# Queries and keys of an attention layer kept in one stack of interleaved pairs, its parts copied into slots on chip

## The chip, the cores and the metric

The kernel runs on one core of a Trainium2 chip. The metric is device time in microseconds (us) from launch to end, the median of several runs. The engines are TensorE (PE, its weight loads shown as PEld), VectorE (DVE), ScalarE (ACT), GpSimd (POOL) and SyncE (SP), which issues most of the transfers; ACT issues a few too.

## What is computed

A transformer layer in float32: 16 sequences of 256 tokens, 128 features, 16 heads of 8 features.

```python
qkv = target @ w_qkv
scores = einsum('bhqd,bhkd->bhqk', q, k) / sqrt(8)      # causal
x1 = layernorm(x + layernorm(softmax(scores) @ v @ w_proj + b_proj + x))
# mixture of 14 experts, the best 2 for each token
x2 = layernorm(x1 + clip(x1 + w0 * out0 + w1 * out1, -100, 100))
```

## The kernel before

**Stages.** The attention of the 16 sequences, the router and the scatter of token rows to `sorted_rows` run as one software pipeline from the start to about 300 us of the profiled span. Then a table of tiles is worked out, 77 tiles of 128 rows go through the experts, and a final stage gathers and normalises. Only the first stage is touched by the change.

**The loop.** `run` calls each engine's `body(t, r, lap)` for `t` = 0 to 21, with `r = t % 4`; each body has eight steps `u`. Iteration `t` projects and stacks sequence `t`, finds the row maxima of sequence `t-2`, computes the scores of `t-3` and `t-4`, and finishes the norms, the router and the scatter of `t-5` and `t-6`. Every engine executes its own list in order, and semaphores hold the lists together.

**Stacks.** So that bf16 products give near-float32 scores, the projected queries and keys (`projected(t)`, in PSUM, 256 query columns and then 256 key columns) are split in three bf16 parts: `part_h` = bf16(value) by ACT (line 786), `rest` = value - `part_h` by DVE (line 963), `part_m` = bf16(rest) by ACT (line 795), `part_l` = rest - `part_m` by POOL (line 707). Each has 4 buffers. A head's contraction has 64 rows: six groups of 8 rows hold parts (h, h, m, h, l, m of the queries against h, m, h, l, h, m of the keys), and rows 6 and 7 of each 8 hold the row's shift and ones. `q_stack` and `k_stack` hold 8 pairs of heads for each of 4 sequences. Each of twelve transfers for a sequence (`q_stack[n:P:HD, r]` or `k_stack[n:P:HD, r]` from a part, 64 KB, 512-byte rows) puts one part in one group of rows; SP issues them, with two of constants before, in the order h, m, l, each behind a wait for its part (lines 501 to 520). For `t` < 2 (`early`) ACT issues most of those for the keys (lines 792 to 803). All count on `stacked[r]`; `stack_count` is 14 transfers.

**Who reads them.** `maxima(t, r, i)` on PE (line 1333) runs in iteration `t+2` of a sequence in six units; each fills the PSUM pair `M`, adds the mask (line 1339), and may start only when DVE's `reduce(i)` (line 1014) has emptied `M` of the unit before. `scores` (line 1300) runs an iteration later. At `u == 7` the maxima are turned, negated and sent into the stack by two small transfers (line 526).

**DVE's order in an iteration.** `reduce(0)`, aggregation, `reduce(1)`, `yg`, `reduce(2)`, `ys`, `split(t)` (the `rest` of this iteration's sequence), `reduce(3)` with nothing in between, `bn_stats` and `bn_aggr` of `ys` (lines 1093 and 1098), `reduce(4)`, half of the heads' normalisation, `reduce(5)`, the other half, then a wait for the router's product and `dve.max` (line 1113), `y`, and `measure_y` of the next iteration. The row centres that POOL works out from line 1098 go to ACT (line 820), PE and back to line 1113. In iterations 0 and 1 `split` stands in other company: `fold_ident`, `split`, `masks_below` (lines 950, 951), `keep_values`, `numbers` (line 939 is its first operation), a memset, and then the copy of the third sequence's transposed input (line 1000), for which PE waits before its third projection (line 1385). PE does that projection ahead of the first `maxima`.

## Time and profile before

| what | value |
|---|---|
| median of 3 runs | 457.07 us (456.77 to 459.35) |
| profiled execution | span of 498.4 us |
| busy share of the span | PE 74%, PEld 54%, DVE 62%, ACT 56%, POOL 60% |
| mean granted TensorE clock | 0.893 of full speed |
| transfers | 72974 packets, 44.02 MB, mean 88 GB/s |

The profiled execution is one run with the hardware profiler on, and its span is longer than the runs that were timed. A line number in the profile is a line of the kernel before. In the timeline view each row gives the start and the length of an instruction or of several alike, and in brackets how long its engine had been idle before it and who released it. The program's names for tiles that share memory can be those of the owner: `diag` stands for the parts, for `xT` and for `v_aug`, and `both` for `seen`.

### The profile page before, as it was taken

The numbers are of one execution on the slowest core, as the hardware profiler recorded it, in microseconds if no ns is written. First come the engines' busy times: TensorE is split into PE (matmuls) and PEld (weight loads), VectorE is DVE, ScalarE is ACT, GpSimd is POOL, SyncE is SP. The second block draws the span as 40 slices with busy tenths as digits, with TensorE's granted clock in tenths as the row PEclk, the third lists the DMA queues.
The fourth block names the chain that finished last, engine by engine and source line by source line (L and its number), as shares of the span: only waits on it lengthen the run. The fifth ranks groups of instructions, "written<-read, shape, count | busy, mean of one in ns | idle before, by whom it ended". The sixth has DMA issues, their size and how long they took to land. (4 is left out here: it accounts for less than half of the span.)

```text
span 498.4 us, 12846 instructions
## 1 busy us (share of the span) xinstructions
PE 368.3 (74%) x4156; PEld 267.3 (54%) x4156; DVE 309.7 (62%) x963; ACT 278.8 (56%) x685; POOL 300.3 (60%) x480
## 2 busy tenths in 40 slices
PE   5466988978898797879787773178778768777870
PEld 4244555555565555555554442167667758666670
DVE  6635688767677777787777553545545555442286
ACT  2116666675776577567755742256666657643054
POOL 7403546776678667667865887526556555566271
PEclk9559999998999899999998985578899898898995
DMA  5422343334324433442311300322222222220663
GB/s 139 103 56 77 79 115 96 96 96 117 89 81 111 120 88 87 109 115 75 105 38 50 68 23 16 112 71 75 72 76 75 77 78 79 70 84 7 185 217 106
DMA packets 72974, 44.02 MB, mean 88 GB/s; under 512 B 13233, under 2 KB 68931, under 8 KB 72796
## 3 DMA queue, kind: packets, MB, share of 16 engines
q1 hardware_dynamic: 66650, 33.11, 25.2%
q0 software_dynamic: 4640, 9.36, 5.7%
q10 hardware_dynamic: 1618, 0.73, 0.6%
q8 instruction: 34, 0.56, 0.5%
q14 instruction: 32, 0.26, 0.2%
HBM read 18.54 MB, written 12.36 MB: 62 GB/s over the span
## 5 line engine op out<-in xcount | busy, mean ns | idle before, releaser
L1014 DVE TENSOR_REDUCE row_max<-M 128x4 f32<-128x1024 f32 (+1 forms) x96 | 117.2, 1221 | 45.7 <-PE M L1339 34.9
L775 ACT ACTIVATE probs<-S 128x768 f32<-128x768 f32 x128 | 102.4, 817 | 48.9 <-PE S L1308 32.1
L730 POOL DMA_INDIRECT results<-tile_rows x77 | 77.9, 1012 | 61.9 <-DVE tile_rows L1208 42.4
L695 POOL DMA_INDIRECT sorted_rows<-x,row_no x64 | 65.5, 1024 | 34.2 <-DVE row_no L1046 22.6
L1333 PE MATMUL M<-k_stack,q_stack 64*128 64x128 bf16 (+1 forms) x512 | 40.3, 260 | 45.1 <-DVE row_max L1014 42.6
L871 ACT ACTIVATE hT<-S,probs 128x128 f32<-128x128 f32 x154 | 51.8, 380 | 28.9 <-PE S L1527 17.8
L1534 PE MATMUL M<-probs,hT 128*128 128x128 f32 x308 | 54.1, 303 | 10.0 <-DVE tile_rows L1208 7.0
L668 POOL TENSOR_SCALAR_AFFINE_SELECT probs<-probs 128x256 f32<-128x256 f32 x128 | 49.3, 409 | 18.7 <-ACT probs L775 18.4
L1527 PE MATMUL S<-rows_t,probs 128*128 128x128 f32 x308 | 54.7, 307 | 6.7 <-ACT hT L871 5.3
L1199 DVE COPY probs<-experts 128x642 f32 x77 | 44.3, 577 | 24.2 <-DVE tile_rows L1208 12.6
L1358 PE MATMUL O<-probs,diag 128*32 128x256 f32 (+1 forms) x1024 | 56.0, 338 | 0.7 <-DVE row_chosen L1059 0.7
L1534 PEld LDWEIGHTS M<-probs,hT 128*128 128x128 f32 x308 | 46.1, 214 | 12.6 <-issue 11.4
L1527 PEld LDWEIGHTS S<-rows_t,probs 128*128 128x128 f32 x308 | 47.4, 220 | 8.2 <-issue 8.2
L1333 PEld LDWEIGHTS M<-k_stack,q_stack 64*128 64x128 bf16 x512 | 16.0, 98 | 64.7 <-DVE row_max L1014 60.1
L1208 DVE TENSOR_TENSOR tile_rows<-M,probs 128x128 f32<-128x128 f32 x77 | 21.8, 284 | 43.3 <-PE M L1534 23.3
L1300 PE MATMUL S<-q_stack,k_stack 64*128 64x256 bf16 (+1 forms) x512 | 43.5, 251 | 0.4 <-ACT probs L775 0.4
L707 POOL TENSOR_TENSOR diag<-rest,diag 128x512 bf16<-128x512 f32 x16 | 18.5, 1154 | 34.8 <-ACT diag L795 28.5
L1358 PEld LDWEIGHTS O<-probs,diag 128*32 128x32 f32 x1024 | 27.1, 110 | 21.2 <-issue 7.1
L1339 PE MATMUL M<-ident_fold,mask_m 64*128 64x128 bf16 (+1 forms) x384 | 31.9, 247 | 0.0
L881 ACT ACTIVATE diag<-ident,wgt 128x128 f32<-128x128 f32 x64 | 26.5, 414 | 0.0
L1300 PEld LDWEIGHTS S<-q_stack,k_stack 64*128 64x128 bf16 x512 | 16.1, 95 | 18.2 <-issue 15.6
L1113 DVE MAX8 top_v_all<-M 128x8 f32<-128x14 f32 x32 | 4.2, 171 | 34.6 <-PE M L1402 34.6
(218 smaller groups left out, 721.7 us busy)
## 6 DMA issues: line engine op xcount, KB each, us to landing
q_stack<-diag SPq DMA_DIRECT2D x96, 64.0 KB
k_stack<-diag SPq DMA_DIRECT2D x85, 64.0 KB
tile_rows<-sorted_rows SPq DMA_DIRECT2D x77, 64.5 KB
experts<-in_L_ffn_w_dram SPq DMA_DIRECT2D x28, 128.0 KB
xin<-in_L_attn_target_dram SPq DMA_DIRECT2D x16, 128.0 KB, 3.2
xres<-in_L_attn_target_dram SPq DMA_DIRECT2D x16, 128.0 KB, 4.3
out_dram<-probs SPq DMA_DIRECT2D x8, 256.0 KB, 2.3
q_stack<-results SPq DMA_DIRECT2D x7, 256.0 KB, 3.2
```

Source lines behind the costliest of these rows:

```text
L668: last = pool.affine_select(out=diag, in_=diag, compare_op=ALU.is_ge, fill=0.0, base=0, pattern=[[0, 2], [1, P]], channel_multiplier=-1)
L695: pool.indirect_dma_start(sorted_rows, bass.IndirectOffsetOnAxis(ap=row_no[:, q * 2 * TT + n:q * 2 * TT + n + 1], axis=0), x2[:, q, n % 2, ...
L730: pool.indirect_dma_start(results, bass.IndirectOffsetOnAxis(ap=y_rows[:, slot, D:ROW].bitcast(U32), axis=0), y_rows[:, slot, 0:D], None, ...
L775: act.activation(probs[:, n].rearrange("p (a q) -> p a q", a=2), S[n % 2][:, :].rearrange("p (a q) -> p a q", a=2)[:, :, 0:T + P], ACT.Exp ...
L871: act.activation(hT[:, (s - 2) % HR, f], hidden[s % 2 * FC + f], ACT.Gelu, bias=expert_now[:, (s - 2) % XR, AT_B1 + f:AT_B1 + f + 1]).then ...
L1014: dve.tensor_reduce(row_max[:, (r - 2) % R, :, g0:g0 + ng, half], M_both[:, :].rearrange("p (a h k) -> p a h k", a=2, h=ng), X, ALU.max).t ...
L1199: dve.tensor_copy(expert_now[:, q], experts[:, bass.ds(e * SIZE, SIZE)]).then_inc(expert_ready, 1)
L1300: last = pe.matmul(S[n % 2][:, 512 * a + at:512 * a + at + nq], k_stack[rows, b, n, half * P:half * P + P], q_stack[rows, b, n, T - nq:T], ...
L1333: pe.matmul(M[a][:, j * keys:j * keys + keys], q_stack[rows, b, g0 + j, half * P:half * P + P], k_stack[rows, b, g0 + j, 0:keys], start=(j ...
L1358: last = pe.matmul(O[32 * j:32 * j + 32, at + T - nq:at + T], v_aug[:, b, half, h], probs[:, h // 2, (h % 2) * (T + P) + of:(h % 2) * (T + ...
L1527: pe.matmul(hidden[s % 2 * FC + f], expert_now[:, (s - 2) % XR, f * P:f * P + P], rows_t[:, (s - 2) % HR], start=True, stop=True).then_inc ...
L1534: last = pe.matmul(M[s % 2][:, 0:D], hT[:, (s - 4) % HR, f], expert_now[:, (s - 4) % XR, AT_W2 + f * D:AT_W2 + f * D + D], start=(f == 0), ...
```

## The change

One tensor `stack` replaces `q_stack` and `k_stack`. Its columns interleave: for each pair of heads and each half of the sequence, 128 query columns and then 128 key columns. The parts live in `parts`, 2 buffers (`PB`) of 6 slots, where slot `n` holds side by side what the queries and the keys need in row group `n`. So one transfer of 128 KB (1 KB rows) fills one row group for both, six for a sequence and two of constants, and `stack_count` is 8. ACT writes slot 0 as `part_h` and slot 5 as `part_m`. The other slots need copies on chip: in `split`, behind `rest`, DVE makes two copies of 512 columns each (`h` into two slots for queries and two for keys), and a new `copy_m` makes two of 256 columns. `copy_m` stands behind `reduce(3)` (in iterations 0 and 1 directly behind `split`) and waits for `m_split`. POOL's `part_l` becomes two subtractions of 256 columns, one for the queries' slot and one for the keys'. SP's transfers now wait for `m_copied`, ACT's last early one for `h_copied`; the writers of the parts wait by `parts_sent` for the transfers of sequence `t-2`, where they waited for those of `t-4`. The matmuls read the same numbers at new strides. The memsets of the stacks and the buffers that the final stage lays over them are renamed to match, with the same sizes.

```diff
--- before.py
+++ after.py
@@ -140,12 +142,13 @@
         part_at = R * TT * H * 32 + R * T
-        part_h, part_m, part_l = (flat[:, part_at + n * R * T:part_at + (n + 1) * R * T].bitcast(BF16).rearrange(
-            "p (r w q) -> p r w q", r=R, w=2) for n in range(3))
-        assert part_at + 3 * R * T <= 2 * NT * P
-        rest = sb("rest", [P, 2, T])
-        q_stack = sb("q_stack", [P, R, NP, T], BF16)
-        k_stack = sb("k_stack", [P, R, NP, T], BF16)
+        parts = flat[:, part_at:part_at + PB * SLOTS * T].bitcast(BF16).rearrange("p (b n i w q) -> p b n i w q", b=PB, n=SLOTS, i=TT, w=2)
+        part_h, part_m = parts[:, :, 0], parts[:, :, SLOTS - 1]
+        assert part_at + PB * SLOTS * T <= 2 * NT * P
+        rest = sb("rest", [P, TT, 2, P])
+        stack = sb("stack", [P, R, NP, TT, 2, P], BF16)
+        stack_rows = stack[:, :, :, :, :, :].rearrange("p r g i w q -> p r (g i) w q")
+        q_stack, k_stack = stack_rows[:, :, :, 0], stack_rows[:, :, :, 1]
         row_max = sb("row_max", [P, R, 2, NP, TT])
@@ -254,6 +257,11 @@
+        def halves(t):
+            return projected(t).rearrange("p (w i q) -> p i w q", w=2, i=TT)
@@ -420,7 +430,13 @@
-            return 16 * 14 * (t // R + 1)
+            return 16 * 8 * (t // R + 1)
+        def parts_sent(eng, t):
+            if t >= PB:
+                eng.wait_ge(stacked[(t - PB) % R], stack_count(t - PB))
@@ -499,25 +515,22 @@
                             sp.dma_start(k_stack[TILE * a + SHIFT:TILE * a + SHIFT + 2, t],
-                                         shift_ones[0:2, None, :].broadcast_to([2, NP, T])).then_inc(stacked[t], 16)
+                                         shift_ones[0:2, None, 0:P].broadcast_to([2, NP * TT, P])).then_inc(stacked[t], 16)
                     else:
...
                             sp.dma_start(q_stack[TILE * a + SHIFT:TILE * a + SHIFT + 2, r],
-                                         zeros_bf[0:2, None, :].broadcast_to([2, NP, T])).then_inc(stacked[r], 16)
+                                         zeros_bf[0:2, None, 0:P].broadcast_to([2, NP * TT, P])).then_inc(stacked[r], 16)
                     sp.wait_ge(h_split, t + 1)
-                    for n in (0, 1, 3):
-                        sp.dma_start(q_stack[n:P:HD, r], part_h[:, r, 0]).then_inc(stacked[r], 16)
-                    for n in (0, 2, 4) if not early(t) else (2,) if t == 0 else ():
-                        sp.dma_start(k_stack[n:P:HD, r], part_h[:, r, 1]).then_inc(stacked[r], 16)
-                    sp.wait_ge(m_split, t + 1)
-                    for n in (2, 5):
-                        sp.dma_start(q_stack[n:P:HD, r], part_m[:, r, 0]).then_inc(stacked[r], 16)
-                    for n in (1, 5) if not early(t) else ():
-                        sp.dma_start(k_stack[n:P:HD, r], part_m[:, r, 1]).then_inc(stacked[r], 16)
+                    if not early(t):
+                        sp.dma_start(stack[0:P:HD, r], parts[:, t % PB, 0]).then_inc(stacked[r], 16)
+                    sp.wait_ge(m_copied, t + 1)
+                    for n in (1, 2):
+                        sp.dma_start(stack[n:P:HD, r], parts[:, t % PB, n]).then_inc(stacked[r], 16)
+                    if not early(t):
+                        sp.dma_start(stack[5:P:HD, r], parts[:, t % PB, 5]).then_inc(stacked[r], 16)
                     sp.wait_ge(l_split, t + 1)
-                    sp.dma_start(q_stack[4:P:HD, r], part_l[:, r, 0]).then_inc(stacked[r], 16)
-                    if not early(t):
-                        sp.dma_start(k_stack[3:P:HD, r], part_l[:, r, 1]).then_inc(stacked[r], 16)
+                    for n in (3, 4)[early(t):]:
+                        sp.dma_start(stack[n:P:HD, r], parts[:, t % PB, n]).then_inc(stacked[r], 16)
                 if on(t - 2):
@@ -701,10 +714,11 @@
-                        if t >= R:
-                            pool.wait_ge(stacked[r], stack_count(t - R))
+                        parts_sent(pool, t)
                         pool.wait_ge(m_split, t + 1)
-                        pool.tensor_tensor(part_l[:, r], rest[:, :, :], part_m[:, r], ALU.subtract).then_inc(l_split, 1)
+                        for w in range(2):
+                            last = pool.tensor_tensor(parts[:, t % PB, 3 + w, :, w], rest[:, :, w], part_m[:, t % PB, :, w], ALU.subtract)
+                        last.then_inc(l_split, 1)
                     if u == 3 and t == 0:
@@ -781,26 +795,24 @@
-                        if t >= R:
-                            act.wait_ge(stacked[r], stack_count(t - R))
-                        act.copy(part_h[:, r], projected(t).rearrange("p (w q) -> p w q", w=2)).then_inc(h_split, 1)
+                        parts_sent(act, t)
+                        act.copy(part_h[:, t % PB], halves(t)).then_inc(h_split, 1)
                     if u == 0 and on(t) and early(t):
                         act.wait_ge(keys_zeroed[t], 1)
+                        act.wait_ge(queries_zeroed[t], 1)
                         act.wait_ge(h_split, t + 1)
-                        act.dma_start(k_stack[0:P:HD, r], part_h[:, r, 1]).then_inc(stacked[r], 16)
+                        act.dma_start(stack[0:P:HD, r], parts[:, t % PB, 0]).then_inc(stacked[r], 16)
                     if u == (0 if early(t) else 3) and on(t):
                         act.wait_ge(rest_left, t + 1)
-                        act.copy(part_m[:, r], rest[:, :, :]).then_inc(m_split, 1)
+                        act.copy(part_m[:, t % PB], rest[:, :, :, :]).then_inc(m_split, 1)
                     if u == 0 and on(t) and early(t):
-                        for n in (2, 4)[t == 0:]:
-                            act.dma_start(k_stack[n:P:HD, r], part_h[:, r, 1]).then_inc(stacked[r], 16)
                         act.wait_ge(m_split, t + 1)
-                        for n in (1, 5):
-                            act.dma_start(k_stack[n:P:HD, r], part_m[:, r, 1]).then_inc(stacked[r], 16)
+                        act.dma_start(stack[5:P:HD, r], parts[:, t % PB, 5]).then_inc(stacked[r], 16)
+                        act.wait_ge(h_copied, t + 1)
                         act.wait_ge(l_split, t + 1)
-                        act.dma_start(k_stack[3:P:HD, r], part_l[:, r, 1]).then_inc(stacked[r], 16)
+                        act.dma_start(stack[3:P:HD, r], parts[:, t % PB, 3]).then_inc(stacked[r], 16)
                     if u == 3 and on(t - 4):
@@ -960,8 +972,19 @@
                 after(dve, l_split, t)
-                dve.tensor_tensor(rest[:, :, :], projected(t).rearrange("p (w q) -> p w q", w=2), part_h[:, r],
+                dve.tensor_tensor(rest[:, :, :], halves(t), part_h[:, t % PB],
                                   ALU.subtract).then_inc(rest_left, 1)
+                for w in range(2):
+                    last = dve.tensor_copy(parts[:, t % PB, 2 - w:5 - w:2, :, w],
+                                           part_h[:, t % PB, None, :, w].broadcast_to([P, 2, TT, P]))
+                last.then_inc(h_copied, 1)
+            def copy_m(t):
+                dve.wait_ge(m_split, t + 1)
+                for w in range(2):
+                    last = dve.tensor_copy(parts[:, t % PB, 1 + w, :, w], part_m[:, t % PB, :, w])
+                last.then_inc(m_copied, 1)
@@ -988,20 +1011,22 @@
                     dve.tensor_copy(xT[:, 1], prepared(1)[0]).then_inc(xT_copied, 1)
-                    dve.memset(zeroed(q_stack[:, 1]), 0).then_inc(queries_zeroed[1], 1)
+                    dve.memset(q_words[:, 1], 0).then_inc(queries_zeroed[1], 1)
                     fold_ident()
                     split(t, r)
+                    copy_m(t)
                     masks_below()
...
                     numbers()
-                    dve.memset(zeroed(q_stack[:, 2]), 0).then_inc(queries_zeroed[2], 1)
+                    dve.memset(q_words[:, 2], 0).then_inc(queries_zeroed[2], 1)
                 if t == 1:
...
                     split(t, r)
+                    copy_m(t)
                     keep_gate()
                     keep_values(t, r)
-                    dve.memset(zeroed(q_stack[:, 3]), 0).then_inc(queries_zeroed[3], 1)
+                    dve.memset(q_words[:, 3], 0).then_inc(queries_zeroed[3], 1)
                 def reduce(i):
@@ -1087,6 +1112,8 @@
                 reduce(3)
+                if on(t) and not early(t):
+                    copy_m(t)
                 if on(t - 5):
@@ -1297,8 +1324,8 @@
                         rows = slice(TILE * a, TILE * a + TILE)
-                        last = pe.matmul(S[n % 2][:, 512 * a + at:512 * a + at + nq], k_stack[rows, b, n, half * P:half * P + P],
-                                         q_stack[rows, b, n, T - nq:T], start=(half == 0), stop=True, skip_group_check=True)
+                        last = pe.matmul(S[n % 2][:, 512 * a + at:512 * a + at + nq].rearrange("p (i q) -> p i q", q=P), stack[rows, b, n, half, 1],
+                                         q_stack[rows, b, TT * n + TT - nq // P:TT * n + TT], start=(half == 0), stop=True, skip_group_check=True)
                 if n not in SELECTED:
@@ -1330,8 +1357,8 @@
                         rows = slice(TILE * a, TILE * a + TILE)
-                        pe.matmul(M[a][:, j * keys:j * keys + keys], q_stack[rows, b, g0 + j, half * P:half * P + P],
-                                  k_stack[rows, b, g0 + j, 0:keys], start=(j == 0), stop=False, skip_group_check=True)
+                        pe.matmul(M[a][:, j * keys:j * keys + keys].rearrange("p (i q) -> p i q", q=P), stack[rows, b, g0 + j, half, 0],
+                                  k_stack[rows, b, TT * (g0 + j):TT * (g0 + j) + half + 1], start=(j == 0), stop=False, skip_group_check=True)
                 for c in range(2):
```

## Rows read from the trace of the kernel before

**Rows 1.** Head of the page: the span, and each engine's busy time.
```profile
span 498.4 us, 12846 instructions
...
PE 368.3 (74%) x4156; PEld 267.3 (54%) x4156; DVE 309.7 (62%) x963; ACT 278.8 (56%) x685; POOL 300.3 (60%) x480
```

**Rows 2.** Busy time by stretch: start:end, length, then PE, PEld, DVE, ACT, POOL; clock; DMA.
```profile
16.00:300.00 284.00, 228.30 (x3260) 145.09 (x3256) 198.47 (x527) 175.46 (x333) 183.87 (x340) 0.94 0.32 86
```

**Rows 3.** Waits of the whole span: engine, line, releaser; us in total, times, longest.
```profile
DVE row_max L1014 <- PE M L1339: 34.9, 62, 3.4
DVE top_v_all L1113 <- PE M L1402: 34.6, 16, 4.9
...
DVE row_max L1014 <- remote: 9.4, 7, 1.4
```

**Rows 4.** Timeline of DVE in iteration 9: start, us, line, tiles, count [idle before].
```profile
134.17 0.69 DVE L963 TENSOR_TENSOR rest<-G,diag 128x512 f32<-128x512 f32 x1
136.27 1.23 DVE L1014 TENSOR_REDUCE row_max<-M 128x4 f32<-128x1024 f32 x1 [1.42 <-remote]
137.41 0.47 DVE L1093 BATCH_NORM_STATS2 stats<-ys 128x6 f32<-128x128 f32 x2
138.02 0.25 DVE L1098 BATCH_NORM_AGGREGATE moments<-stats 128x2 f32<-128x6 f32 x2
138.19 1.19 DVE L1014 TENSOR_REDUCE row_max<-M 128x4 f32<-128x1024 f32 x1
```

**Rows 5.** The same view, iterations 3 (38 us) and 10 (151 us).
```profile
38.82 0.68 DVE L963 TENSOR_TENSOR rest<-G,diag 128x512 f32<-128x512 f32 x1
39.50 1.23 DVE L1014 TENSOR_REDUCE row_max<-M 128x4 f32<-128x1024 f32 x1
41.33 1.23 DVE L1014 TENSOR_REDUCE row_max<-M 128x4 f32<-128x1024 f32 x1 [0.60 <-PE M L1339]
...
151.06 0.68 DVE L963 TENSOR_TENSOR rest<-G,diag 128x512 f32<-128x512 f32 x1
152.22 1.23 DVE L1014 TENSOR_REDUCE row_max<-M 128x4 f32<-128x1024 f32 x1 [0.47 <-PE M L1339]
```

**Rows 6.** Timeline of POOL in iterations 9 and 10.
```profile
134.65 0.96 POOL L695 DMA_INDIRECT sorted_rows<-x,row_no  x1 [0.30 <-issue]
135.66 1.15 POOL L707 TENSOR_TENSOR diag<-rest,diag 128x512 bf16<-128x512 f32 x1
...
152.55 1.15 POOL L707 TENSOR_TENSOR diag<-rest,diag 128x512 bf16<-128x512 f32 x1
```

**Rows 7.** Timeline of DVE at the start.
```profile
7.53 0.69 DVE L963 TENSOR_TENSOR rest<-S,diag 128x512 f32<-128x512 f32 x1 [0.36 <-ACT diag L786]
...
8.40 0.22 DVE L951 COPY mask_s<-mask_s 64x256 bf16<-64x256 bf16 x1
...
9.10 3.04 DVE L939 TENSOR_SCALAR region_bf<-expert_no 64x14 bf16<-64x14 f32 x2
```

**Rows 8.** Timeline of POOL at the start.
```profile
8.99 1.15 POOL L707 TENSOR_TENSOR diag<-rest,diag 128x512 bf16<-128x512 f32 x1 [2.06 <-ACT diag L795]
10.08 1.84 POOL L627 MEMSET k_stack<- 128x1024 uint32 x2
```

**Rows 9.** Instructions of line 939: durations in ns, least, median, most.
```profile
L939 DVE TENSOR_SCALAR region_bf<-expert_no x2: 173/1504/2836, 9.1 to 12.0; 64x14 bf16<-64x14 f32 x2
```

**Rows 10.** Timeline of PE at the start: the last projection, then the first maxima.
```profile
13.78 2.07 PE L1385 MATMUL G<-diag,wqk 128*128 128x256 f32 x4 [3.11 <-DVE diag L1000]
15.78 0.61 PE L1333 MATMUL M<-k_stack,q_stack 64*128 64x256 bf16 x4
```

**Rows 11.** Timeline of SP's queue: the last transfer issued for sequence 0.
```profile
11.45 0.60 SPq L518 DMA_DIRECT2D q_stack<-diag  x1
```

**Rows 12.** Transfers into q_stack: from issue to landing.
```profile
DMA to landing us min/median/max: 2.2/3.1/3.3
```

**Rows 13.** Instructions of line 720, an addition on POOL of 256 columns.
```profile
L720 POOL TENSOR_TENSOR x_bproj<-xres,bproj_all x16: 727/733/743, 58.0 to 302.2; 128x256 f32<-128x256 f32 x16
```

More of the change, by code:

```diff
@@ L221, in transformer_layer @@
         hT = sb("hT", [P, HR, FC, P])
-        got = [stack[:, :, :, :].rearrange("p r h q -> p (r h q)").bitcast(F32)[:, 0:NT * D].rearrange(
-            "p (i d) -> p i d", d=D) for stack in (q_stack, k_stack)]
+        got_both = stack[:, :, :, :, :, :].rearrange("p r h i w q -> p (r h i w q)").bitcast(F32)
+        got = [got_both[:, k * NT * D:(k + 1) * NT * D].rearrange("p (i d) -> p i d", d=D) for k in range(2)]
         late = probs[:, :, :].rearrange("p n q -> p (n q)")
@@ L626, in zero_keys @@
                 for i in some:
-                    pool.memset(zeroed(k_stack[:, i]), 0).then_inc(keys_zeroed[i], 1)
+                    pool.memset(k_words[:, i], 0).then_inc(keys_zeroed[i], 1)
             def more_constants():
@@ L913, in _ @@
         def _(dve):
-            dve.memset(zeroed(q_stack[:, 0]), 0).then_inc(queries_zeroed[0], 1)
+            dve.memset(q_words[:, 0], 0).then_inc(queries_zeroed[0], 1)
             dve.memset(ones_bf[:, :], 1.0).then_inc(numbered, 1)
```

11 lines of the change are left out of this document (8 added, 3 removed).

## The prediction

> **What bounds the kernel now.** I read the head of the page first: no engine is busy for more than 74% of the span [rows 1]. That points at waits between engines and not at one full engine. The chain that ended last covers only the last few microseconds, so it says nothing of the stage that changes. I therefore went on by stretch. From 16 to 300 us, where the sequences run, PE is busy for 228 of 284 us, DVE for 198, POOL for 184 and ACT for 175, and the transfer engines are at 0.32 [rows 2]. The transfers that the change merges are thus not a full resource.
>
> The list of waits then shows which engine holds which: DVE waits 34.9 us for the maxima's products, 34.6 us for the router's product and 9.4 us more in front of the same reduction for something that the profile calls remote [rows 3]. None of the large ones is a wait for a transfer. Last I read DVE's timeline through one iteration in the middle [rows 4]. It shows a ring. DVE reduces `M`, PE fills `M` again, and between two reductions DVE does its other work. Behind `reduce(3)` (start 136.27) come line 1093, line 1098 and `reduce(4)` without a gap: 137.41, 138.02, 138.19. So in this place DVE's own instructions set the pace: what is put between 1093 and the reduction ahead of it moves `reduce(4)`, `reduce(5)` and all behind them. Line 1098 also opens the chain over POOL, ACT and PE at whose end DVE waits in line 1113, so that wait moves along and gives nothing back. The sequences' stage is a loop of about 16.9 us, the distance from `rest` at 134.17 to `rest` at 151.06 [rows 4, 5], and most of that loop is DVE's instructions and their answers from PE.
>
> In front of `reduce(3)` there is one gap, of 1.42 us in iteration 9 [rows 4], of 0.47 us in iteration 10, and none in iteration 3 [rows 5]. The gap is there from iteration 6 on. Seven times it is called remote, 9.4 us in all [rows 3]. I can't name its cause. I take it to be PE's true end of work, which the profile only models. It matters because the first pair of new copies falls into it.
>
> **What goes away.** Six transfers of a sequence, and with them six issues of 0.60 us on SP [rows 11]. SP's queue isn't waited for in the loop: the sequence stacked in iteration t is read in t+2, over 16 us later. I cost this at nothing. The cover is that distance; without it, as at the start, a transfer counts (below). ACT's two writes keep their size and cost nothing. The matmuls' strides change, the columns don't: nothing.
>
> **POOL's subtraction.** One of 512 columns takes 1.15 us [rows 6]. Two of 256 will take up to 0.733 us each, the price of an addition of that width [rows 13], so 1.47 us against 1.15, at least 1.15. Hidden by POOL's wait before its next row of the chain, it costs nothing itself, but it is a longer time in which POOL holds what DVE's copies need.
>
> **The copies on DVE.** The nearest row is a bf16 copy of 256 columns, 0.22 us [rows 7]. Two such one behind the other overlap a little: I take 0.35 us for `copy_m` (bounds 0.30 and 0.44). A copy of 512 columns isn't in the trace. Its floor is the 0.22 us of half the width, its ceiling the 0.69 us of the subtraction over 512 columns [rows 7]. I take 0.27, nearer to the copy, because it is the same operation, and so 0.5 us for the pair (bounds 0.44 and 1.38).
>
> The page "VectorE: DVE Perf Modes" of the Trainium skill, section "The TRN2 errata", gives 58 cycles plus a quarter of the columns for a bf16 copy, which is an estimate of 0.2 us for 512 columns and 0.13 us for 256. By it the pairs would be 0.4 and 0.25 us and the whole sum below about 1.5 us smaller.
>
> Now place by place.
>
> (a) Start. In iteration 0, `split` ends at 8.22 us, then come 0.5 us of copies, and `copy_m` waits for ACT's `part_m`, which POOL starts on at 8.99 [rows 7, 8]. So `copy_m` ends at 9.3 at best. `masks_below`, `keep_values` and `numbers` are queued behind it. Line 939 shows what POOL does to such operations: one took 173 ns and the other 2836 ns [rows 9]. The long one began at 9.10 and lasted until POOL's subtraction and two memsets, 8.99 to 11.92, were over [rows 7, 8]. Behind it stand a memset and the copy that the third projection waits for, and the projection, 13.78 to 15.85, ends where the first `maxima` starts, 15.78 [rows 10]. So the start of the ring hangs on DVE's list, not on the stacks: the last transfer is issued by 12.05 [rows 11] and lands up to 3.3 us later [rows 12], at 15.35. With the change POOL's stretch ends 0.3 us later, and the masks' copies may be caught by it as well, with `keep_values` and the rest of the list behind them. Floor +0.3. Ceiling +2.5, if `copy_m` itself is caught until 12.2 and the transfers behind it land at about 18. I take +1.0, nearer to the floor, since DVE is ready before POOL.
>
> The page "SBUF — State Buffer" of the skill, section "Who interferes with whom", says that a VectorE copy from SBUF to SBUF in a two-port mode and a GpSimd instruction exclude each other for a whole instruction, whichever began first. The 2836 ns agree with it.
>
> (b) `split`'s copies where `reduce(3)` follows `rest` at once: iterations 3, 4 and 5, as 38.82 plus 0.68 is 39.50 [rows 5]. 3 x 0.5 = 1.5 (one pattern, three iterations), and 0.2 for iteration 2, an estimate for a place that is like it but has some idle time. Sum 1.7.
>
> (c) The same copies in iterations 6 to 15: the gap covers them, at nothing. If the gap weren't there in a run without the profiler, or if DVE's copy waited for POOL's indirect transfer (0.96 us from 134.65 [rows 6]), they would cost up to 0.5 x 10 = 5 us.
>
> (d) `copy_m` in iterations 5 to 15: behind `reduce(3)` nothing is idle [rows 4]. 11 x 0.35 = 3.9. In iterations 2 to 4 `reduce(4)` waits 0.60 us for PE anyway [rows 5], which covers it.
>
> (e) `copy_m` meets POOL. In iteration 10 `reduce(3)` ends at 153.45 [rows 5], while POOL's subtraction starts at 152.55 [rows 6] and will last until 152.55 + 1.47 = 154.02. By (a) the copy waits 0.57 us. Iterations 5, 6 and 15 are like it, the others not: in 9, `reduce(3)` ends at 137.50 and POOL's pair at 135.66 + 1.47 = 137.13. 4 x 0.52 = 2.1. Floor 0, if the copy gets in between the two subtractions.
>
> Sum: 1.0 + 1.7 + 0 + 3.9 + 0 to 2.1 = 8.7 us on a profiled execution of 498.4 us. The runs shown have a median of 457.07 us, 0.917 of that, and I scale by it: +8.0 us, **465.0 us**.
>
> **The rivals.**
>
> *The ring has slack that I don't see.* The forecast needs that every delay of DVE moves the whole loop. DVE still idles 34.6 us before line 1113 [rows 3], and if half of the delays vanish there or in PE's work, the terms (b), (d) and (e) shrink to about 3 us, plus 1.0: 457 + 4 x 0.917 = 460.7; with nothing but (a) left it is 458. For it: PE is the busiest engine. Against it: the chain to line 1113 starts behind `copy_m`.
>
> *The traffic sets the gap (faster).* The waits called remote stand exactly where SP issues a burst of transfers of parts. If that traffic delays what `reduce(3)` waits for, half the number of rows moved could give back the 9.4 us, and if an iteration from 6 on is paced by it, the new copies run in its cover: -9.4 + 1.0 + 1.7 = -6.7, so 457 - 6.1 = 451 us. It decides against the forecast as soon as it gives back over 0.9 us per iteration from 6 to 15. Against it: the transfer engines are at 0.32 [rows 2], and iteration 10 has the same traffic and a gap of 0.47. The page "DMA: Bandwidth & Descriptors", section "Rules for kernel authors", advises to merge small transfers, as those under 64 KB are mostly overhead; by that rule the change should gain, where somebody waits for a transfer. No row shows one who does.
>
> *The copies cost their ceiling.* `copy_m` is caught at the start (+2.5 for +1.0), and the wide copies cost 0.69 each: (b) 4.6, (c) 0, and (d), (e) as before: 2.5 + 4.6 + 3.9 + 2.1 = 13.1, so 469; with (c) uncovered 474.
>
> **How the numbers follow.** Forecast (all delays of DVE in line) 0.50, range 460 to 469. Slack 0.25, and I give 0.2 of it to results within 1%, the rest above. Traffic 0.15. Ceiling 0.10. A measurement of this kernel can tell about 1%, 4.6 us, from no change. The forecast's lower edge gives another 0.10 within 1%. So faster by over 1%: 0.15; within 1%: 0.32; slower by over 1%: 0.53. The range that holds 8 in 10 leaves out half of the traffic case and half of the ceiling case: 453 to 471.
>
> **What would show each step.** In the profile of the changed kernel: the wide copies at 0.25 to 0.30 us and the narrow at 0.15 to 0.22, some of them stretched to over 0.5 where POOL subtracts (a, e); line 1093's start later behind `reduce(3)` by 0.35 us (d); the gap before `reduce(3)` in iterations 6 to 15 shorter by 0.5 us, with `reduce(3)` at the same distance from `rest` (c), or at a shorter one (traffic); no idle left ahead of it in 3 to 5 (b); the first `maxima` at 16 to 17 us (a). The distance from one `rest` to the next should grow from 16.9 to about 17.3 us. The prediction is wrong if that distance doesn't grow although the copies are in line, or if the first `maxima` comes at 18 us or later.

## The result and the profile after

The kernel after took 468.87 us (median of 4 runs, 468.66 to 469.87), the kernel before 457.56 us beside it (4 runs, 456.77 to 459.35). The ratio is 1.0236 (95% interval 1.0211 to 1.0262): 11.3 us slower, where 8.0 had been predicted; 468.87 lies inside both stated ranges (460 to 469 and 453 to 471). One execution of this whole study, of the kernel before with the row numbers late, took 1052.87 us for a reason that isn't known, and its ratio leaves it out.

The profiled execution of before on which the prediction rests was an untypical one: span 498.4 us, while the timed runs took 457. So the same kernel was profiled again, at 456.8 us, and comparisons are made against that profile (called before, second profile). A span is shorter than the time of the same execution by about 1.8 us. Heads of the two pages, before (second profile) and after:

```profile
span 456.8 us, 12846 instructions
PE 357.6 (78%) x4156; PEld 257.7 (56%) x4156; DVE 308.9 (68%) x963; ACT 280.6 (61%) x685; POOL 301.9 (66%) x480
```

```profile
span 466.9 us, 12838 instructions
PE 358.3 (77%) x4156; PEld 259.6 (56%) x4156; DVE 324.6 (70%) x1027; ACT 282.0 (60%) x685; POOL 305.8 (65%) x496
```

DVE has 64 instructions more and 15.7 us more busy time; PE's is the same within a microsecond. Waits of the whole kernel after (engine, line, releaser: us, times, longest), which answer to [rows 3]:

```profile
DVE top_v_all L1140 <- PE M L1429: 34.4, 16, 4.9
DVE row_max L1039 <- PE M L1366: 28.2, 54, 4.0
```

The wait for the router's product has kept its length (33.6 us in the second profile of before, 34.6 in [rows 3]): it absorbed nothing. The wait for the maxima's products is 2.8 us shorter than in the second profile (31.0), so little of DVE's additional work fell into idle time. The third wait of [rows 3], called remote, is missing here, and it is missing in the second profile of before too. Now one iteration on DVE's timeline (start, us, line, tiles, count), first before (second profile), then after:

```profile
115.05 0.60 DVE L1084 SCALAR_TENSOR_TENSOR ys<-yg,rstd,x_beta 128x128 f32<-128x128 f32 x2
115.57 0.68 DVE L963 TENSOR_TENSOR rest<-G,diag 128x512 f32<-128x512 f32 x1
116.17 1.21 DVE L1014 TENSOR_REDUCE row_max<-M 128x4 f32<-128x1024 f32 x1
117.31 0.47 DVE L1093 BATCH_NORM_STATS2 stats<-ys 128x6 f32<-128x128 f32 x2
117.91 0.25 DVE L1098 BATCH_NORM_AGGREGATE moments<-stats 128x2 f32<-128x6 f32 x2
118.07 1.19 DVE L1014 TENSOR_REDUCE row_max<-M 128x4 f32<-128x1024 f32 x1
```

```profile
105.87 0.68 DVE L975 TENSOR_TENSOR rest<-G,diag 128x512 f32<-128x512 f32 x1
106.47 0.48 DVE L978 COPY diag<-diag 128x512 bf16<-128x512 bf16 x2
106.87 1.22 DVE L1039 TENSOR_REDUCE row_max<-M 128x4 f32<-128x1024 f32 x1
108.00 0.35 DVE L986 COPY diag<-diag 128x256 bf16<-128x256 bf16 x2
108.27 0.48 DVE L1120 BATCH_NORM_STATS2 stats<-ys 128x6 f32<-128x128 f32 x2
108.88 0.25 DVE L1125 BATCH_NORM_AGGREGATE moments<-stats 128x2 f32<-128x6 f32 x2
109.04 1.19 DVE L1039 TENSOR_REDUCE row_max<-M 128x4 f32<-128x1024 f32 x1
...
121.92 0.68 DVE L975 TENSOR_TENSOR rest<-G,diag 128x512 f32<-128x512 f32 x1
```

Before, `reduce(3)` starts 0.60 us after `rest` with no idle time between them; the gap of 1.42 us of [rows 4] isn't there. After, it starts 1.00 us behind `rest`: the wide pair costs 0.40 us in line. What an instruction costs "in line" is read in this way throughout: by how much later the instruction behind it starts. From `reduce(3)` to `reduce(4)` it was 1.90 and is 2.17: the narrow pair costs 0.27. From one `rest` to the next it was 15.38 us in nearly all iterations from 6 on and is 16.05 (121.92 - 105.87). The difference, 0.67, is the sum of the two pairs.

The whole ledger, from the starts of `rest` in the two traces (iteration 2 at 21.70 and 24.17 us, iteration 15 at 223.51 and 234.27) and the end of the last reduction (260.05 and 271.35):

| stretch | before (second profile) | after | more |
|---|---|---|---|
| start to `rest` of iteration 2 | 21.70 | 24.17 | 2.47 |
| iteration 2 to 4 | 32.60 | 32.65 | 0.05 |
| 4 to 5 | 15.16 | 16.15 | 0.99 |
| 5 to 6 | 15.35 | 16.03 | 0.68 |
| 6 to 7 | 15.38 | 16.87 | 1.49 |
| 7 to 15 | 123.32 | 128.40 | 5.08 |
| 15 to the last reduction's end | 36.54 | 37.08 | 0.54 |
| the rest of the kernel | 196.75 | 195.55 | -1.20 |
| span | 456.8 | 466.9 | 10.1 |

Before has one iteration of 15.66 in "7 to 15"; so 8 x 0.67 appear as 5.08. The last stretch isn't touched by the change, and over the profiles taken it varies between 195.2 and 198.2 us. The first profile of before is the exception, with 223.5.

### The profile page after: what moved, and what is told of

It is laid out like the page before. It is cut to its first block and busy times, and to the rows that moved or that the text cites. A ratio compares the mean times of both kernels' runs of the same rounds, so it can differ in the third digit from the quotient of the medians.

```text
span 466.9 us, 12838 instructions
## 1 busy us (share of the span) xinstructions
PE 358.3 (77%) x4156; PEld 259.6 (56%) x4156; DVE 324.6 (70%) x1027; ACT 282.0 (60%) x685; POOL 305.8 (65%) x496
## 3 DMA queue, kind: packets, MB, share of 16 engines
q1 hardware_dynamic: 54058, 33.04, 26.7%
HBM read 18.54 MB, written 12.36 MB: 66 GB/s over the span
## 5 line engine op out<-in xcount | busy, mean ns | idle before, releaser
L1360 PE MATMUL M<-stack 64*128 64x128 bf16 (+1 forms) x512 | 40.5, 260 | 40.1 <-DVE row_max L1039 38.1
L1226 DVE COPY probs<-experts 128x642 f32 x77 | 48.5, 631 | 23.7 <-DVE tile_rows L1235 21.5
L883 ACT ACTIVATE hT<-S,probs 128x128 f32<-128x128 f32 x154 | 48.9, 364 | 3.2 <-PE S L1554 2.0
L1554 PE MATMUL S<-rows_t,probs 128*128 128x128 f32 x308 | 49.6, 286 | 0.0
L1561 PEld LDWEIGHTS M<-probs,hT 128*128 128x128 f32 x308 | 41.6, 196 | 14.0 <-issue 10.4
L1360 PEld LDWEIGHTS M<-stack 64*128 64x128 bf16 x512 | 16.0, 97 | 60.0 <-DVE row_max L1039 55.7
L720 POOL TENSOR_TENSOR diag<-rest,diag 128x256 bf16<-128x256 f32 x32 | 23.3, 746 | 35.6 <-ACT diag L809 35.2
L1327 PE MATMUL S<-stack 64*128 64x256 bf16 (+1 forms) x512 | 43.7, 252 | 0.4 <-ACT probs L789 0.4
L1554 PEld LDWEIGHTS S<-rows_t,probs 128*128 128x128 f32 x308 | 43.1, 203 | 0.0
L1327 PEld LDWEIGHTS S<-stack 64*128 64x128 bf16 x512 | 16.5, 96 | 18.0 <-issue 15.7
```

The lines of the kernel that those rows point to most:

```text
L883: act.activation(hT[:, (s - 2) % HR, f], hidden[s % 2 * FC + f], ACT.Gelu, bias=expert_now[:, (s - 2) % XR, AT_B1 + f:AT_B1 + f + 1]).then ...
L1226: dve.tensor_copy(expert_now[:, q], experts[:, bass.ds(e * SIZE, SIZE)]).then_inc(expert_ready, 1)
L1327: last = pe.matmul(S[n % 2][:, 512 * a + at:512 * a + at + nq].rearrange("p (i q) -> p i q", q=P), stack[rows, b, n, half, 1], q_stack[row ...
L1360: pe.matmul(M[a][:, j * keys:j * keys + keys].rearrange("p (i q) -> p i q", q=P), stack[rows, b, g0 + j, half, 0], k_stack[rows, b, TT * ( ...
L1554: pe.matmul(hidden[s % 2 * FC + f], expert_now[:, (s - 2) % XR, f * P:f * P + P], rows_t[:, (s - 2) % HR], start=True, stop=True).then_inc ...
L1561: last = pe.matmul(M[s % 2][:, 0:D], hT[:, (s - 4) % HR, f], expert_now[:, (s - 4) % XR, AT_W2 + f * D:AT_W2 + f * D + D], start=(f == 0), ...
```

## Experiments

The theory after the result: DVE's instructions stand in the ring and each costs its time in line; merging the transfers and the strides costs and gives nothing. The rivals: the merged stack costs or gains something itself (bigger transfers that leave later, two buffers in place of four), or POOL's subtraction in two is what costs. Each run has the kernel before beside it on the same chip.

**Before once more.** No edit; it is the second profile above.

> The kernel before, unchanged, for a second profile: the first one has a span of 498.4 us beside a median of 457. If the gap in front of reduce(3) is the kernel's own, the distance from one rest to the next is again 16.9 us in iterations 6 to 15 and the span is near 498. If it belonged to that one execution, the distance is 15.3 us (as from iteration 5 to 6 in the first profile: 67.76 to 83.11), the gap is gone, and the span is about 456 us.

Ratio 1.0008 (0.9978 to 1.0038); distance from `rest` to `rest` 15.38 us, no gap ahead of `reduce(3)`. The gap that the prediction used as cover is no property of the kernel. The first profile was disturbed elsewhere too: of its 41.6 additional microseconds 26.7 lie behind the last reduction, in stages that have nothing to do with `split`, and there DVE's line 1208 waited another 18.8 us for what the profile calls remote, a wait that the second profile doesn't have. What the disturbance was stays open.

**Copies without the merge.** The kernel before, with the four copies going into a tensor that nobody reads, in the places that they have in the kernel after; stack, transfers and POOL as before.

```diff
+                for w in range(2):
+                    dve.tensor_copy(spare_all[:, t % 2, 0:4].rearrange("p (s w) q -> p s w q", s=2)[:, :, w], part_h[:, r, w:w + 1].broadcast_to([P, 2, T]))
...
+            def copy_m(t, r):
+                dve.wait_ge(m_split, t + 1)
+                for w in range(2):
+                    dve.tensor_copy(spare_all[:, t % 2, 4 + w], part_m[:, r, w])
```

> The kernel before with its twelve transfers, its stacks and its one subtraction on POOL, plus only the four copies on DVE at the places of the change, into a tensor that nobody reads. Theory (every copy is in line on DVE): 10 to 12 us slower than before, 467 to 469.5 us, with the distance from rest to rest at 16.0 us. Rival (the loss comes from the transfers, the strides or the fewer buffers): 457 to 460 us.

473.97 us, ratio 1.037 (1.0308 to 1.0432), distance 16.43 us: slower than the kernel after, and slower than had been expected (467 to 469.5). DVE and POOL in one of its iterations:

```profile
106.91 0.72 DVE L976 COPY spare_all<-diag 128x256 bf16<-128x256 bf16 x2
...
106.25 1.15 POOL L710 TENSOR_TENSOR diag<-rest,diag 128x512 bf16<-128x512 f32 x1
```

The narrow pair takes 0.72 us, not 0.35: it starts while POOL's single subtraction runs (to 107.40) and ends 0.23 us after it, one copy's length. So the copies alone explain all of the loss and more, and something in the kernel after gives part of it back.

**The merge without the copies.** The kernel after with three slots, each transfer reading the nearest slot that exists (`PART`), no copies, POOL's subtraction in one. Queries and keys then have the same part in each row group, so the scores lack the products of different parts.

```diff
-    SLOTS = 6
+    SLOTS = 3
+    PART = (0, 1, 1, 2, 2, 1)
...
-                    sp.wait_ge(m_copied, t + 1)
+                    sp.wait_ge(m_split, t + 1)
                     for n in (1, 2):
-                        sp.dma_start(stack[n:P:HD, r], parts[:, t % PB, n]).then_inc(stacked[r], 16)
+                        sp.dma_start(stack[n:P:HD, r], parts[:, t % PB, PART[n]]).then_inc(stacked[r], 16)
...
-                for w in range(2):
-                    last = dve.tensor_copy(parts[:, t % PB, 2 - w:5 - w:2, :, w],
-                                           part_h[:, t % PB, None, :, w].broadcast_to([P, 2, TT, P]))
...
-                    copy_m(t)
```

> The changed kernel without the four copies: six transfers of 128 KB, each of one part for queries and keys alike, so that the row groups hold h, m, m, l, l, m on both sides and the scores lack the mixed products (part of the computation is changed). Two buffers of parts, POOL's subtraction in one piece. Theory: as fast as before, 456.5 to 458.5 us, since nobody waits for the transfers. Rival 1 (merging gives something back that the copies hide): 454 us or less. Rival 2 (fewer buffers, larger transfers or new strides cost time): 461 us or more.

459.08 us, ratio 1.0008 (0.998 to 1.0035); distance 15.38, as before. Six transfers for twelve, new strides and two buffers, taken together, are worth nothing either way; they were not tried one by one.

**Copies without the merge, POOL's subtraction in two.**

```diff
-                        pool.tensor_tensor(part_l[:, r], rest[:, :, :], part_m[:, r], ALU.subtract).then_inc(l_split, 1)
+                        for w in range(2):
+                            last = pool.tensor_tensor(part_l[:, r, w], rest[:, w], part_m[:, r, w], ALU.subtract)
+                        last.then_inc(l_split, 1)
```

> The kernel with the copies alone (twelve transfers), with one edit more: POOL's subtraction of 512 columns in two of 256, as the change has it. The copies alone had a distance of 16.42 us from rest to rest where the changed kernel has 16.05, and its pair of narrow copies took 0.72 us where the changed kernel's takes 0.35. Theory (a narrow copy of DVE stands behind POOL's long subtraction, and gets in behind a short one): the distance falls to 16.05 us, the pair to 0.35 us, and the time by about 4 to 5 us, to 468 to 470. Rival (the merged transfers gave the 0.37 us back): no change, 472 to 475 us.

468.97 us, ratio 1.029 (1.0259 to 1.0321), distance 16.06: in distance and median this is the kernel after, without its stack. (Against the kernel before on its own chip it loses 12.2 us where the kernel after lost 11.3, which the two intervals hardly tell apart.) Its iteration of the same place:

```profile
106.73 0.35 DVE L978 COPY spare_all<-diag 128x256 bf16<-128x256 bf16 x2
...
106.08 1.53 POOL L711 TENSOR_TENSOR diag<-rest,diag 128x256 bf16<-128x256 f32 x2
```

The copies are at full speed and POOL's pair takes 1.53 us. Splitting the subtraction thus saves 0.37 us per iteration, 16.43 to 16.06, where the prediction had charged the longer pair with a wait.

**Each pair alone** (the kernel before with only the wide, or only the narrow copies, POOL in one; one execution each).

> The kernel before with only the two wide copies behind rest. Theory: they are in line, so the distance from rest to rest is 15.38 + 0.40 = 15.78 us from iteration 6 on. If a slack of the ring covered them it would stay at 15.38.

> The kernel before with only the two narrow copies behind reduce(3), with POOL's subtraction in one piece. Theory: in line too, with POOL's part: without the wide copies reduce(3) ends 0.4 us earlier against POOL, so the wait for POOL is longer, and the distance is 15.38 + 0.27 + 0.4 to 0.8 = 16.05 to 16.45 us. If the narrow copies cost only their own time: 15.65 us.

Wide only: 461.64 us, distance 15.79, +0.41. Narrow only: 472.64 us, distance 16.43, +1.05, of which 0.27 are its own and 0.78 the wait for POOL. Without the wide copies ahead of them, the narrow ones start earlier relative to POOL and wait for nearly the whole subtraction:

```profile
107.59 1.13 DVE L973 COPY spare_all<-diag 128x256 bf16<-128x256 bf16 x2
...
107.34 1.16 POOL L710 TENSOR_TENSOR diag<-rest,diag 128x512 bf16<-128x512 f32 x1
```

So the pairs aren't additive with POOL in one: 0.41 + 1.05 is 1.46, both together cost 1.05.

**The masks first** (the kernel after, `masks_below` ahead of `split` in iteration 0; one execution).

> The changed kernel with masks_below ahead of split in iteration 0. In the changed kernel the two copies of the masks wait from 10.07 to 12.5 us for POOL's memsets, and the third sequence's copy starts at 14.58. Theory: the masks' copies run at 7.2 us without a wait, line 951 is then the one that POOL holds, and the third sequence's copy starts at about 14.0 us, the first maxima 0.5 us earlier; the distance of 16.05 us stays. Rival (the start is bound by the landing of the first stack): the first maxima don't move.

```diff
+                    masks_below()
                     split(t, r)
                     copy_m(t)
-                    masks_below()
```

469.46 us. The masks' copies took 0.22 us each at 7.11 and 7.25 instead of 2.37 and 1.92, and the first reduction came at 17.75 instead of 18.59 us. Of this gain 0.60 us was left at the last reduction's end (270.75 for 271.35), and it doesn't show in the time of the one execution.

**The row numbers late** (the kernel before, `numbers` and its memset at the end of iteration 1).

> The kernel before with numbers() and the memset of the third query stack moved from iteration 0 to the end of iteration 1 on DVE, so that the copy for the third projection no longer stands behind the 2.8 us that line 939 waits for POOL. Theory (the start hangs on DVE's list): the first maxima start up to 0.5 us earlier, then the landing of the first stack bounds them, so 0.3 to 1 us faster, 456.5 to 457.2 us. Rival (the start is bound by transfers already): no difference.

```diff
-                    numbers()
-                    dve.memset(zeroed(q_stack[:, 2]), 0).then_inc(queries_zeroed[2], 1)
                 if t == 1:
...
+                    numbers()
+                    dve.memset(zeroed(q_stack[:, 2]), 0).then_inc(queries_zeroed[2], 1)
```

457.94 us, ratio 1.001 (0.9985 to 1.0035), although the first reduction is at 15.23 instead of 16.11 us. No gain was measured, where 0.3 to 1 us had been expected: a microsecond at the start is less than what this measurement tells apart.

**The narrow copies on ACT.** The kernel after, with them behind ACT's `part_m`:

```diff
+                        for w in range(2):
+                            last = act.copy(parts[:, t % PB, 1 + w, :, w], rest[:, :, w])
+                        last.then_inc(m_copied, 1)
```

> The kernel after, with the narrow copies of the middle parts made by ScalarE instead of VectorE. Theory (what stands on VectorE's ring costs its time in line, 0.40 us for the wide copies and 0.27 us for the narrow ones): 15.38 + 0.40 = 15.78 us from rest to rest, and no meeting with GpSimd's subtraction in iteration 6: 464 to 465 us. Rival that the one-byte traffic or the later landing of the merged transfers sets the pace: 468 to 469 us as the kernel after. If ScalarE becomes late with its own work for the ring: 470 us or more.

463.36 us, ratio 1.0102 (1.006 to 1.0145), distance 15.78: 15.38 plus the wide pair's 0.40. ACT takes 0.71 us for the two, more than DVE, and it costs nothing that shows. At the start DVE's narrow copies don't stand in the way either: the first reduction is at 16.81 us.

**DVE's work spread over the refills.** If DVE's work costs only where there is more of it between two reductions than PE takes to fill `M` again (its refill), the kernel before can be made faster by moving it. Half of `yg` goes behind `reduce(0)`, the other half and half of `ys` behind `reduce(1)`, so that only half of `ys` and `rest` stand between `reduce(2)` and `reduce(3)`.

```diff
+                if on(t - 5):
+                    multiply_gamma(0)
...
+                    multiply_gamma(1)
...
+                    add_beta(0)
+                reduce(2)
...
+                    add_beta(1).then_inc(ys_done, 1)
```

> The kernel before with only the places of VectorE's other work moved within an iteration: the first output half and the row numbers go to where TensorE refills the score banks after reduce(0) and reduce(1), so that less VectorE work stands between reduce(2) and reduce(3). Theory: VectorE work costs time only where, between two reductions, it is more than TensorE's refill of about 0.6 us; then the ring gets shorter by 0.20 to 0.26 us, rest to rest 15.15 instead of 15.38 us, 16 times: 454 us (3 to 4 us under the kernel before). Rival: VectorE is simply full, every instruction counts wherever it stands; then nothing changes: 15.38 and 457 to 458 us. If the output half waits for what GpSimd or ScalarE deliver for it, 460 us or more.

453.98 us, ratio 0.9911 (0.9883 to 0.9939), distance 15.12. DVE in one iteration:

```profile
110.53 0.35 DVE L1052 SCALAR_TENSOR_TENSOR yg<-y,moments,gamma_all 128x128 f32<-128x128 f32 x1
110.80 0.19 DVE L1080 TENSOR_REDUCE both<-both 128x14 bf16<-128x42 bf16 x1
110.94 1.23 DVE L1014 TENSOR_REDUCE row_max<-M 128x4 f32<-128x1024 f32 x1
112.09 0.34 DVE L1052 SCALAR_TENSOR_TENSOR yg<-y,moments,gamma_all 128x128 f32<-128x128 f32 x1
112.34 0.20 DVE L1046 TENSOR_REDUCE row_no<-row_chosen 128x4 uint32<-128x56 f32 x1
112.47 0.34 DVE L1057 SCALAR_TENSOR_TENSOR ys<-yg,rstd,x_beta 128x128 f32<-128x128 f32 x1
112.89 1.23 DVE L1014 TENSOR_REDUCE row_max<-M 128x8 f32<-128x1024 f32 x1
114.03 0.34 DVE L1057 SCALAR_TENSOR_TENSOR ys<-yg,rstd,x_beta 128x128 f32<-128x128 f32 x1
114.29 0.68 DVE L963 TENSOR_TENSOR rest<-G,diag 128x512 f32<-128x512 f32 x1
114.89 1.22 DVE L1014 TENSOR_REDUCE row_max<-M 128x4 f32<-128x1024 f32 x1
```

The idle time of 0.24 us ahead of the second reduction, which the kernel before has there, is filled; `reduce(2)` to `reduce(3)` is 2.00 us instead of 2.26 (113.91 to 116.17 before). The same amount of work in other places is 4.8 us less than the kernel before beside it (458.76). The rival that DVE is simply full falls. The diff shows only the new places; the old ones are emptied.

**Both edits together** (the spread, and the row numbers late).

> The kernel with the moved output halves, and in addition the row numbers of the start and a memset put behind iteration 1, as in the run that did only that. Theory: 15.15 us per iteration and a first reduction 0.9 us earlier (15.2 instead of 16.1 us): 453 us. Rival that VectorE is full: 457 to 458 us.

454.54 us, ratio 0.9914 (0.9883 to 0.9946). The distance is 15.12 again, and the earlier start adds nothing that can be measured. Of all kernels tried the spread one is the one to keep: it beats both given kernels.

## Why the prediction was right, and where its steps were not

Direction, range and mechanism held: DVE's place in the ring decides, and the transfers are off it. But the sum came out as near as it did because errors met: (a) and (c) were too low by 5.5 us together, (b), (d) and (e) too high by 2.4. That 468.87 still fell below the forecast's upper edge of 469 is luck. Its terms, in microseconds of span:

| term | predicted | in the traces | how it is read |
|---|---|---|---|
| (a) start | 1.0 | 2.5 | first reduction 18.59 for 16.11 |
| (b) wide pairs, iterations 2 to 5 | 1.7 | 0.8 | 0.05 up to iteration 4, about 0.35 in 4, 0.40 in 5 |
| (c) wide pairs, 6 to 15 | 0 | 4.0 | 10 x 0.40 |
| (d) narrow pairs, 5 to 15 | 3.9 | 3.0 | 11 x 0.27 |
| (e) meeting POOL | 2.1 | 1.5 | 0.82 in iteration 6, about 0.64 in 4 |
| sum | 8.7 | 11.8 | the ledger has 11.3 up to the last reduction |

The ledger's 11.3 also holds before's one long iteration (-0.3) and a tail of 0.54 where the terms have 0.67. Its last stretch gives 1.2 back, which is no effect that the runs tell from scatter.

**(a) failed in size.** The step's own ceiling was met, by another way than it named. DVE and POOL at the start of the kernel after:

```profile
9.21 0.83 DVE L986 COPY diag<-diag 128x256 bf16<-128x256 bf16 x2 [0.33 <-ACT diag L809]
10.07 2.37 DVE L962 COPY mask_m<-mask_m 64x256 bf16<-64x256 bf16 x1
...
14.58 0.36 DVE L1024 COPY diag<-G 128x256 f32<-128x256 f32 x1
...
15.58 0.48 DVE L978 COPY diag<-diag 128x512 bf16<-128x512 bf16 x2
16.35 0.83 DVE L986 COPY diag<-diag 128x256 bf16<-128x256 bf16 x2 [0.28 <-ACT diag L809]
17.10 0.16 DVE L968 COPY gate_t<-M 128x14 f32<-128x14 f32 x1
...
18.59 1.16 DVE L1039 TENSOR_REDUCE row_max<-M 128x4 f32<-128x1024 f32 x1
...
9.26 1.33 POOL L720 TENSOR_TENSOR diag<-rest,diag 128x256 bf16<-128x256 f32 x2 [2.31 <-ACT diag L809]
10.53 1.83 POOL L640 MEMSET stack<- 128x1024 uint32 x2
```

`copy_m` was caught only a little (0.83 for 0.35). The masks' copy behind it was, for 2.37 us, until POOL's memsets were over at 12.36. That made the third sequence's copy 0.95 us late (14.58, before 13.63). The step had named this possible victim, and its 1.0 us is about what that cost. What it didn't see at all is the other 1.5 us: in iteration 1 both pairs stand ahead of `gate_t`, with a wait for ACT and a stretch of 0.83 between them, and `gate_t` comes at 17.10 for 14.63. With the masks first the first reduction is 0.84 us earlier, which bears out the first part. With the narrow copies on ACT neither mask copy is caught (0.23 and 0.22 us), `gate_t` comes at 14.93 and the first reduction 1.8 us earlier, where it waits 0.32 us for PE: there both parts are gone. The prediction's own sign, the start of the first `maxima`, came at 17.36 us, behind the 16 to 17 that it had named and ahead of the 18 at which it would have been wrong.

**(b) was mis-sized.** Up to iteration 4 the distances hardly grew, 32.60 to 32.65 us. In that stretch TensorE's clock is still at its lower level (1.2 GHz) for a part that differs from run to run: windows of before (second profile), after, and the merge without copies, whose columns are those of [rows 2]:

```profile
36.00:48.00 12.00, 9.18 (x99) 5.41 (x101) 5.49 (x5) 5.66 (x10) 3.01 (x7) 0.59 0.26 66
```

```profile
36.00:48.00 12.00, 10.42 (x98) 6.52 (x94) 7.80 (x10) 4.82 (x7) 2.06 (x4) 0.50 0.25 67
```

```profile
36.00:48.00 12.00, 8.33 (x134) 5.14 (x132) 5.89 (x6) 6.71 (x12) 3.41 (x7) 0.97 0.25 68
```

At the lower level the same groups of PE's matmuls take 1.5 to 1.7 times as long (between 38 and 46 us, the group of line 1366 in the kernel after 0.42 us for 0.28 in line 1339, first profile of before; line 1481 1.22 for 0.71 in line 1454), and in iteration 3 DVE waits for them even ahead of `reduce(3)`:

```profile
39.63 1.22 DVE L1014 TENSOR_REDUCE row_max<-M 128x4 f32<-128x1024 f32 x1 [0.33 <-PE M L1339]
```

That is before, second profile, where `reduce(3)` starts 1.01 us behind `rest` (38.62). After it starts 1.01 us behind it too (41.09 to 42.10): the wide pair lies in that wait. The first profile had the higher level there, and so the prediction saw no idle time in [rows 5]. In the run of the copies without the merge the higher level was granted from 40 us on, and there the pair did cost: `reduce(3)` 1.00 us behind `rest` (40.47 to 41.47) for 0.68 in [rows 5]. So how much of (b) appears hangs on the clock that an execution happens to have in iteration 3.

**(c) is the step that failed.** It rested on a gap of unknown cause in one execution that was 41 us longer than the timed ones, though the same step put 5 us on the case without it. The runs showed that case: 0.40 x 10. The loop of 16.9 us was wrong by the same gap; it is 15.38. The growth that was predicted for the distance, about 0.4, is 0.67. Scaling by 0.917 was a mistake of the same kind: an undisturbed run is shorter because it lacks gaps, and DVE's instructions are as long in it as in the other.

**(d) and the prices of the copies.** All instructions of the two lines in the kernel after (ns, least, median, most):

```profile
L978 DVE COPY diag<-diag x32: 281/282/311, 8.4 to 235.1; 128x512 bf16<-128x512 bf16 x32
```

```profile
L986 DVE COPY diag<-diag x32: 211/216/2447, 9.2 to 236.5; 128x256 bf16<-128x256 bf16 x32
```

A wide copy is 0.28 us for the 0.27 taken, a narrow one 0.22. In line they cost less than they last, since each overlaps the instruction behind it: 0.40 for a pair of 0.48, 0.27 for one of 0.35. The estimate from the page "VectorE: DVE Perf Modes" of the Trainium skill, section "The TRN2 errata", 0.2 and 0.13 us for one, is below what the records list and at what a copy costs in line (0.20 and 0.135). The same section says itself that this row comes out below the duration of a single operation.

**(e): right that they meet, wrong on how.** It expected the longer pair of subtractions to hold the copies in iterations 5, 6, 10 and 15. Only 6 of these was held, and 4, which wasn't named. POOL and DVE of the kernel after, first around iteration 6, then 7:

```profile
L720 POOL TENSOR_TENSOR diag<-rest,diag x2: 672/675/678, 90.8 to 91.4; 128x256 bf16<-128x256 f32 x2
...
L986 DVE COPY diag<-diag x2: 212/606/999, 91.2 to 92.1; 128x256 bf16<-128x256 bf16 x2
```

```profile
L720 POOL TENSOR_TENSOR diag<-rest,diag x2: 664/781/898, 107.4 to 108.0; 128x256 bf16<-128x256 f32 x2
...
L986 DVE COPY diag<-diag x2: 215/216/217, 108.0 to 108.1; 128x256 bf16<-128x256 bf16 x2
```

In iteration 7 DVE is ready at 108.00, just as POOL's first subtraction ends; its copies take 215 and 217 ns and POOL's second subtraction takes 898 ns for 664. In iteration 6 DVE was ready at 91.17, in the midst of the first, and its first copy took 999 ns, through both. The floor that the step had named, "the copy gets in between the two subtractions", is what happens in 5 and from 7 on, and that is why splitting POOL's subtraction gained 0.37 us per iteration over one piece. In iteration 4 DVE was ready at 58.95, just as the first subtraction ended, and only its first copy got in (215 ns). The second took 2447 ns, until the second subtraction and a memset of 1.81 us were over, though `reduce(4)` behind it is recorded from 59.70 on and only about 0.64 us of the stretch shows in line:

```profile
L986 DVE COPY diag<-diag x2: 215/1331/2447, 59.0 to 59.1; 128x256 bf16<-128x256 bf16 x2
...
58.31 1.38 POOL L720 TENSOR_TENSOR diag<-rest,diag 128x256 bf16<-128x256 f32 x2 [4.85 <-ACT diag L809]
59.64 1.81 POOL L658 MEMSET tile_rows<- 128x2064 f32 x1
```

The rule of the page "SBUF — State Buffer" of the Trainium skill, section "Who interferes with whom", is that the two exclude each other for a whole instruction, and these rows agree with it. But a copy can be held for several instructions of POOL in a row: 2.37 us for a mask's copy and 2.45 us here. Which of two that are ready gets in is not shown: the second copy did from 7 on (217 ns) and didn't in 4.

**The rivals.** *Slack*: the waits for the router's product didn't shrink, and each 0.67 us arrived in the distance; it falls, but for the stretch at the lower clock. *Traffic sets the gap*: with the gap went its ground, and the merge alone is at 1.0008. The advice of the page "DMA: Bandwidth & Descriptors" of the Trainium skill, section "Rules for kernel authors", to merge small transfers gained nothing: nobody here waits for one, and at 64 KB they were not under the size that it names. *Ceiling*: its price for the start came true, its 0.69 for a wide copy didn't (0.28). Its 469 was the number nearest to the measured one, by luck: it had (b) at 4.6 for 0.8 and (c) at 0 for 4.0.

Three of the prediction's sums don't come out. Half of (b), (d) and (e) is 3.9 us, not 3, so the slack rival's number is 461.5 and not 460.7. The ceiling rival with (c) uncovered would have to take its own 1.38 us for a pair in (c) as well, 10 x 1.38, which gives about 482 and not 474. And (e) works out a wait of 0.57 us for iteration 10 and then takes 0.52. None of them moves the forecast by more than 0.2 us.

## What to carry to other kernels

Before a gap is used as cover, ask whether the profiled execution is like the timed ones: here it was 9% longer, and the gap was its own. In a ring of two engines, look at each place between two of its turns: in this one, work cost time only where it was more than the other engine's answer took, and moving work from a full place to a place with idle time gave 0.9% for no work saved, while merging twelve transfers into six gave nothing, as nobody waited for them. Where VectorE's bf16 copies meet GpSimd's instructions, shorter instructions on GpSimd can be cheaper for the whole although they are dearer for GpSimd.

## What the runs showed of the hardware

A narrow copy on DVE (216 ns) was stretched to as much as 2447 ns, across a subtraction and a memset of POOL in a row. A pair that was ready as a subtraction of POOL ended got in ahead of the next and delayed that by about 0.23 us (898 for 664 ns); in iteration 4, ready at the same moment, only the first of the pair did. What decides this was not tried. In a part of the start, which of TensorE's two levels is granted between 36 and 48 us differs between runs (0.50, 0.59 and 0.97 of full speed above), and with it one iteration takes 13.8 or 15.7 us (iterations 3 to 4 of the merge without copies, and of before, second profile). That is a scatter of nearly 2 us which no edit of this study explains, and it is larger than the microsecond at the start that could not be measured.
